# Running maxima of magnitudes on ScalarE, two loads on another queue, and X ahead of the constants

**Trace summary.** The page is one execution under the profiler, slowest core; times in us unless marked ns, Lnnn a source line. Parts: engine busy times, 40 slices in busy tenths (PEclk is TensorE's granted clock), DMA queues, the critical chain, the costliest instruction groups (busy, mean ns, idle before and its releaser), DMA issues.

```text
span 2891.5 us, 32461 instructions; the slowest of 8 cores (2882.5 to 2891.5 us)
## 1 busy us (share of the span) xinstructions
PE 2670.1 (92%) x10214; PEld 1163.2 (40%) x10214; DVE 1809.0 (63%) x2063; ACT 802.4 (28%) x998; POOL 63.8 (2%) x92
## 2 busy tenths in 40 slices
PE   5999999999989999998999999998988699899996
PEld 2445334334544433353434333454433244344443
DVE  3654655773485477566666888438367775766772
ACT  2331322451151156313313655115011110111100
POOL 0000000000000000000000000000000000000000
PEclk9999999999999999999999999999999899999998
DMA  5425525324424432255074222522231214224124
GB/s 173 117 74 171 164 83 194 110 65 161 146 88 164 149 88 74 89 195 182 30 240 131 74 73 78 158 92 74 95 124 59 73 66 153 95 81 146 51 88 153
DMA packets 96741, 333.88 MB, mean 115 GB/s; under 512 B 14400, under 2 KB 27456, under 8 KB 83776
## 3 DMA queue, kind: packets, MB, share of 16 engines
q1 hardware_dynamic: 89664, 306.64, 33.2%
q0 software_dynamic: 6912, 25.17, 2.2%
HBM read 273.03 MB, written 37.75 MB: 107 GB/s over the span
## 4 chain that ended last, share of the span: by engine, by line
PE 69%; DVE 13%; DVEq 6%; issue 5%; ACT 3%; DMA 3%; SPq 1%; ACTq 0%; POOL 0%; POOLq 0%
PE ps L475 16%; PE ps L554 12%; PE ps L941 11%; PE ps L538 8%; PE ps L518 8%; PE ps L953 4%; DVE am_t L1060 2%; PE ps L496 2%; DVEq L1071 2%; PE ps L545 2%; DVE prod L1069 2%; DVE acc_t L661 1%; ACT P L766 1%; PE ps L506 1%; DVE P L646 1%
## 5 line engine op out<-in xcount | busy, mean ns | idle before, releaser
L475 PE MATMUL ps<-X,wring 128*128 128x512 f32 x1280 | 561.3, 596 | 18.1 <-ACT X L727 18.1
L941 PE MATMUL ps<-z,gu 128*128 128x512 f16 x2048 | 467.9, 392 | 36.2 <-DVE gt L1045 24.0
L766 ACT ACTIVATE P<-ps,consts 128x1024 f32<-128x1024 f32 (+3 forms) x496 | 416.5, 879 | 223.3 <-PE ps L518 89.2
L554 PE MATMUL ps<-QA,wring 128*128 128x512 f32 x1024 | 452.0, 603 | 0.0
L538 PE MATMUL ps<-P,V 128*64 128x512 f32 (+3 forms) x1984 | 382.2, 496 | 44.3 <-DVE P L646 43.8
L518 PE MATMUL ps<-QA,K 64*128 64x512 f32 (+3 forms) x1984 | 381.0, 502 | 8.9 <-ACT P L766 7.5
L475 PEld LDWEIGHTS ps<-X,wring 128*128 128x128 f32 x1280 | 243.1, 191 | 328.4 <-issue 328.2
L941 PEld LDWEIGHTS ps<-z,gu 128*128 128x128 fp8e4 x2048 | 204.8, 101 | 300.2 <-issue 76.0
L554 PEld LDWEIGHTS ps<-QA,wring 128*128 128x128 f32 x1024 | 197.9, 194 | 258.3 <-issue 258.3
L518 PEld LDWEIGHTS ps<-QA,K 64*128 64x128 f32 x1984 | 167.6, 187 | 240.4 <-issue 229.9
L668 DVE TENSOR_TENSOR acc_t<-acc_t,P 128x1024 f32<-128x1024 f32 (+1 forms) x240 | 254.8, 1062 | 10.8
(11 more groups left out here) (115 smaller groups left out, 1845.1 us busy)
## 6 DMA issues: line engine op xcount, KB each, us to landing
wring<-wsl SPq DMA_DIRECT2D x80, 1024.0 KB, 7.5
wf<-wgu SPq DMA_DIRECT2D x128, 512.0 KB, 4.7
wf<-wdn SPq DMA_DIRECT2D x64, 512.0 KB, 4.1
gu<-qgu SPq DMA_DIRECT2D x64, 512.0 KB, 3.2
QA<-rot SPq DMA_DIRECT2D x256, 64.0 KB, 2.0
dnw<-qdn SPq DMA_DIRECT2D x16, 1024.0 KB, 4.8
X<-xL SPq DMA_DIRECT2D x16, 512.0 KB, 10.9
xn_scr<-X POOLq DMA_DIRECT2D x16, 512.0 KB, 3.1
```

The costliest lines, as they stand in the source:

```text
L475: mm = e.matmul(bank(k, u, b), ws[:, kc * 256 + b * 128:kc * 256 + b * 128 + 128], wx[:, kc * TW:(kc + 1) * TW], start=kc == 0, stop=kc == ...
L554: mm = e.matmul(bank(k, u, b), ws[:, kc * 256 + b * 128:kc * 256 + b * 128 + 128], k.QA[:, kc * TW:(kc + 1) * TW], start=kc == 0, stop=kc ...
L766: e.activation(halves(po, i.qoff, i.N), halves(slot(k, u), i.qoff, i.N), AF.Exp, bias=c_[:, 0:1], scale=0.125).then_inc(m["free%d" % (u % ...
L941: mm = e.matmul(bank(k, u, b), k.gu[:, o:o + 128], z[:, kc * TW:(kc + 1) * TW], start=kc == 0, stop=kc == NC - 1)
```

**Old kernel.**

| | before |
|---|---|
| time, median of 3 (range) | 2918.51 us (2906.11 to 2942.71) |
| profiled execution: its time, span of the slowest core | 2893.3 us, 2891.5 us |
| TensorE busy | 2670.1 us (92%) |
| VectorE busy | 1809.0 us (63%) |
| ScalarE busy | 802.4 us (28%) |
| chain of waits: PE, DVE, DVE's sequencer | 69%, 13%, 6% |

**Task.**

```python
xn = layernorm(x)
h = xn + global_latent_attn(rmsnorm(xn, norm1_w), ...)   # 16 heads, causal
s = h + local_gqa_attn(rmsnorm(h, norm2_w), ...)         # 16 heads, window 256
def bitlinear(a, w):     # per token: 127 / max|a|; per matrix: 1 / mean|w|, weights to -1, 0, 1
    return act_quant(a) @ weight_quant(w).T
g = silu(bitlinear(silu(bitlinear(xn, w_gate)) * bitlinear(xn, w_up), w_down))   # 1024 -> 4096 -> 1024
out = x + s * g
```

**Modification.** The maxima: ScalarE writes |x| of each pair of feature chunks to `ab` (events qa for xnf, ha for prod), and VectorE keeps a running maximum (qv, hv). The xF and sF loads (lx, ls) are issued by GpSimd in place of SyncE. The last down pair is split into two banks with their own events (dn, dne). The scaling at tile 1 is spread over its first eight steps. At the start X is loaded first on SyncE's queue, the constants on ScalarE's, and for tile 0 the squares go to QA and are summed by TensorE. The second norm's scale (lnv) is formed after the first pair of X is normalized.

```diff
@@ events, FFN tiles @@
             yield "G", t, i, next(use)
...
+            if i:
+                yield "hv", t, i - 1, None
             if t == 1 and i == 0:
+                yield "hv", 0, 15, None
                 yield "ht", 0, 0, next(use)
                 yield "hb", 0, 0, next(use)
-                for a in range(16):
-                    yield "hz", 0, a, None
+            if t == 1 and i < 8:
+                yield "hz", 0, 2 * i, None
+                yield "hz", 0, 2 * i + 1, None
             if t:
                 yield "hr", t - 1, i, None
+            if t + 1 < NT and 4 <= i < 8:
+                yield "qa", t + 1, i - 4, None
             yield "U", t, i, next(use)
+            if t + 1 < NT and 4 <= i < 8:
+                yield "qv", t + 1, i - 4, None
+            yield "ha", t, i, None
+            if i == 15 and t:
+                yield "hv", t, i, None
...
-                if i == 4:
-                    yield "qm", t + 1, 0, None
-                if i == 5:
+                if i == 9:
                     yield "qt", t + 1, 0, next(use)
-                if i == 6:
+                if i == 11:
                     yield "qb", t + 1, 0, next(use)
-                if 7 <= i < 11:
-                    yield "qz", t + 1, i - 7, None
+                if 12 <= i < 16:
+                    yield "qz", t + 1, i - 12, None
@@ sync_attention, load @@
         if n == 0:
+            load_slice(e, k, 0)
             e.dma_start(out=k.cs[:, :], in_=k.rope[0, 0]).then_inc(m["cs"], 16)
-            load_slice(e, k, 0)
@@ tensor_attention, lnst of tile 0 @@
+            for j in range(4):
+                e.wait_ge(m["lsq"], j + 1)
+                if j == 3:
+                    e.wait_ge(m["lns"], 3)
+                    for h in range(2):
+                        e.matmul(bank(k, u, 0), tb["mean"][:, :], k.rot[0][:, h * TW:(h + 1) * TW],
+                                 start=h == 0, stop=h == 1)
+                for h in range(2):
+                    o = j * 1024 + h * TW
+                    mm = e.matmul(bank(k, u, 1), tb["mean"][:, :], k.QA[:, o:o + TW],
+                                  start=j == 0 and h == 0, stop=j == 3 and h == 1)
@@ tensor_ffn, the last down pair @@
+    if what == "dne":
+        for kc in range(32):
+            mm = tensor_down(e, k, bank(k, u, 0), n, 4 * n + i, kc, 1)
+        mm.then_inc(m["full%d" % (u % 3)], 1)
@@ vector_ffn @@
-    if what == "qm":
-        e.wait_ge(m["xf"], 16 * (n + 1))
-        e.reduce_max(k.am1[:, 0:TW], by_column(k.xnf[:, :]), AX.X, apply_absolute_value=True).then_inc(m["am1"], 1)
+    if what == "qv":
+        e.wait_ge(m["abs"], ABS[("qa", n, i)])
+        if i:
+            e.tensor_tensor(k.am1[:, :], k.am1[:, :], k.ab[:, 0:TW], ALU.max)
+            e.drain()
+        e.tensor_tensor(k.am1[:, :], k.am1[:, :] if i else k.ab[:, 0:TW], k.ab[:, TW:2 * TW], ALU.max
+                        ).then_inc(m["abm"], 1)
+        e.drain()
+    if what == "hv":
+        e.wait_ge(m["abs"], ABS[("ha", n, i)])
+        if i == 0:
+            e.tensor_copy(k.am2[:, :], k.ab[:, :]).then_inc(m["abm"], 1)
+        else:
+            e.tensor_tensor(k.am2[:, :], k.am2[:, :], k.ab[:, :], ALU.max).then_inc(m["abm"], 1)
+        e.drain()
+        if i == 15:
+            e.tensor_tensor(k.am2[:, 0:TW], k.am2[:, 0:TW], k.am2[:, TW:2 * TW], ALU.max).then_inc(m["am2"], 1)
@@ vector_ffn, U @@
-        if i in MAX_ENDS:
...
-            op = e.reduce_max(k.am2[:, h:h + TW], by_column(k.prod[:, a * 1024:(i + 1) * 1024]), AX.X,
-                              apply_absolute_value=True)
@@ scalar_ffn @@
+    if what in ("qa", "ha"):
+        if what == "ha":
+            wait_free(e, k, USE[("U", n, i)])
+        else:
+            e.wait_ge(m["xf"], 16 * (n + 1))
+        if ABS[(what, n, i)] > 1:
+            e.wait_ge(m["abm"], ABS[(what, n, i)] - 1)
+        src = k.xnf if what == "qa" else k.prod
+        e.activation(k.ab[:, :], src[:, i * 1024:(i + 1) * 1024], AF.Abs).then_inc(m["abs"], 1)
@@ sync_ffn to gpsimd_ffn: lx and ls are issued by GpSimd @@
...
@@ programs @@
 def sync_program(e, k):
-    for name in k.tab:
-        e.dma_start(out=k.tb[name][:, :], in_=k.tab[name][:, :]).then_inc(k.sem["tabs"], 16)
...
 def scalar_program(e, k):
-    e.wait_ge(k.sem["tabs"], 128)
+    for name in k.tab:
+        e.dma_start(out=k.tb[name][:, :], in_=k.tab[name][:, :]).then_inc(k.sem["tabs"], 16)
```

More of the change, by code:

```diff
@@ L171, in events @@
         yield "lnw", 0, j, None
+        if j == 0:
+            yield "lnv", 0, 0, None
     for n in range(2 * NT):
@@ L235, in events @@
                         yield "lnx", t + 1, a, None
+                        if a == 0:
+                            yield "lnv", t + 1, 0, None
                     for a in range(3):
@@ L241, in events @@
                 if j == 0:
-                    yield "qm", 0, 0, None
+                    for a in range(4):
+                        yield "qa", 0, a, None
+                        yield "qv", 0, a, None
                 if j == 1:
@@ L256, in events @@
                     yield "ldn", 0, s, None
+                for s in range(2):
                     yield "lx", 0, s, None
                 yield "ls", 0, 0, None
+            if i:
+                yield "hv", t, i - 1, None
             if t == 1 and i == 0:
+                yield "hv", 0, 15, None
                 yield "ht", 0, 0, next(use)
                 yield "hb", 0, 0, next(use)
-                for a in range(16):
-                    yield "hz", 0, a, None
+            if t == 1 and i < 8:
+                yield "hz", 0, 2 * i, None
+                yield "hz", 0, 2 * i + 1, None
             if t:
                 yield "hr", t - 1, i, None
+            if t + 1 < NT and 4 <= i < 8:
+                yield "qa", t + 1, i - 4, None
             yield "U", t, i, next(use)
+            if t + 1 < NT and 4 <= i < 8:
[3 more added lines that the diff above has]
+                yield "hv", t, i, None
             s = 16 * t + i + 4
@@ L285, in events @@
                 yield "ldn", s // 4, s % 4, None
+                yield "ls", (s - 1) // 4, (s - 1) % 4, None
                 yield "lx", s // 4, s % 4, None
-                yield "ls", (s - 1) // 4, (s - 1) % 4, None
                 if j == 0:
@@ L297, in events @@
         yield "dn", NT - 1, j, next(use)
+        if j == 3:
+            yield "dne", NT - 1, j, next(use)
         if j < 2:
             yield "ldn", NT - 1, j + 2, None
-            yield "lx", NT - 1, j + 2, None
         if j < 3:
             yield "ls", NT - 1, j + 1, None
+        if j < 2:
+            yield "lx", NT - 1, j + 2, None
 EVENTS = list(events())
@@ L358, in acc_bank @@
     return k.ps[:, 3072 + b * 512:3072 + (b + 1) * 512]
+LNS = (0, 3, 9, 15, 21)
 SS_BANK = (0, 1, 0, 1, 1)
@@ L447, in tensor_attention @@
     if what == "lnst":
[L448 to L452, removed]
+        if n:
+            e.wait_ge(m["lns"], LNS[n + 1])
+            for b in range(2):
+                for h in range(2):
+                    mm = e.matmul(bank(k, u, b), tb["mean"][:, :], k.rot[b][:, h * TW:(h + 1) * TW],
+                                  start=h == 0, stop=h == 1)
+        else:
+            for j in range(4):
+                e.wait_ge(m["lsq"], j + 1)
+                if j == 3:
+                    e.wait_ge(m["lns"], 3)
+                    for h in range(2):
+                        e.matmul(bank(k, u, 0), tb["mean"][:, :], k.rot[0][:, h * TW:(h + 1) * TW],
+                                 start=h == 0, stop=h == 1)
+                for h in range(2):
+                    o = j * 1024 + h * TW
+                    mm = e.matmul(bank(k, u, 1), tb["mean"][:, :], k.QA[:, o:o + TW],
+                                  start=j == 0 and h == 0, stop=j == 3 and h == 1)
         mm.then_inc(m["full%d" % (u % 3)], 1)
@@ L573, in vector_attention @@
                             ).then_inc(m["lns"], 1)
+        if i and n:
             e.wait_ge(m["lsq"], 4 * n + i + 1)
@@ L576, in vector_attention @@
     if what == "lnst":
+        if n == 0:
+            e.wait_ge(k.sem["tabs"], 128)
         wait_full(e, k, u)
@@ L581, in vector_attention @@
         e.tensor_tensor(k.rec[:, TW:2 * TW], bank(k, u, 0), k.rec[:, 0:TW], ALU.mult).then_inc(m["free%d" % (u % 3)], 1)
+    if what == "lnv":
         e.tensor_tensor(k.var[:, :], k.var[:, :], k.rec[:, 0:TW], ALU.mult)
@@ L704, in scalar_attention @@
             wait_moved(e, k, 10 * n - 1)
-        if i > 1:
-            e.wait_ge(m["lns"], 6 * n + 2 * i - 2)
-        e.activation((k.sq if i else k.rot[1])[:, :], x_pair(k, n % 2, i), AF.Square).then_inc(m["lsq"], 1)
+        if i > 1 and n:
+            e.wait_ge(m["lns"], LNS[n] + 2 * i - 2)
+        sq = k.QA[:, i * 1024:(i + 1) * 1024] if n == 0 else (k.sq if i else k.rot[1])[:, :]
+        e.activation(sq, x_pair(k, n % 2, i), AF.Square).then_inc(m["lsq"], 1)
     if what == "lnst":
+        if n == 0:
```

(83 more changed lines are left out.)

**Predicted.** TensorE was taken to bound the kernel in the FFN. Idle time 50, clock 15, down-weight load 8, halved last pair 2 and start 9 sum to 84 us off 2918.5: 2834 us, range 2798 to 2868.

**Outcome.** Faster: a run takes 2.8% less time than it did.

The changed kernel takes 2821.86 us (median of 4 runs, 2820.53 to 2840.01) against 2912.31 us before (4 runs, 2900.05 to 2942.71): ratio 0.9722, 95% interval 0.9664 to 0.978. It is 2.8% faster, some 81 us. The ratio goes by the fast runs alone, so it gives less than the 90 us between the two medians.

A forecast was written before the change was run, and what follows sets the result against it.

The forecast's parts named there:

- main mechanism: FFN: VectorE's long maxima, 8.9 us of prod and 7.1 us of xnf, break TensorE's stream, which idles 75 us.
- Idle time: FFN, 1990 to 2645 us: with the maxima cut into pieces, about 50 of TensorE's 75 us idle go.
- The clock: FFN: a steadier TensorE stream holds the granted clock nearer 0.98, saving another 15 us of the 580 us busy.
- two long maxima back to back: FFN, step 4 of a tile: 8.9 us of prod and 7.1 us of xnf, while three PSUM pairs cover some 7 us.
- The queue at the end: End: the down-weight load no longer stands behind an x load that waits for an output store, saving 8 us.
- The halved last pair: End of the kernel: halving the last pair gives 2 us.
- The start: Start: X comes 3.8 us earlier, part of the mean sums moves under loads, two VectorE sums fall away: about 9 us.
- The named other side: FFN: per-step handshake over the single Abs buffer delays Silu and each of 64 steps by 1.5 us, ending at 2925 us.

**Why the prediction came out right.**

The predicted range around 2834 us (2798 to 2868) holds the measured 2822 us, and the direction and main mechanism were right. But that the sum of 84 us met the 84.6 us of core 0 is luck, through errors that cancel: from the first gate matmul to the end the change brought 90.6 us where 75 were forecast, and the start cost 7.4 us where 9 were to be gained.

**The main cause, shown.** VectorE's long maxima stopped TensorE: it ran out of PSUM pairs and of operands while VectorE sat in one instruction. With the maximum of prod put back in blocks of up to 8.9 us, and everything else as changed, the FFN stage (first gate matmul to the end) took 771 us instead of 721. With the maxima in pieces but all on VectorE, where VectorE (523 us) and ScalarE (86 us) were as busy as before (525 and 86 us), it took 730 us against 805 before; some 9 of these 76 us come from the loads moved to GpSimd, which that kernel keeps. So it is the length of the blocks, with the places of the events that follow them, and neither VectorE's total work nor, but for 9 us at most, the use of ScalarE, that mattered. VectorE was busy 65% of that stage before (524.72 of 808.2 us); its share gave no sign that it set the pace. The timeline of before shows one such block:

```profile
2275.76 8.37 PE L941 MATMUL ps<-z,gu 128*128 128x512 f16 x38
2277.46 1.22 DVE L1053 TENSOR_TENSOR prod<-ps,gt 128x1024 f32<-128x1024 f32 x1 [1.51 <-PE ps L941]
2278.84 8.84 DVE L1060 TENSOR_REDUCE am_t<-prod 128x512 f32<-128x5120 f32 x1 [0.15 <-DVE prod L1053]
2287.59 7.02 DVE L1025 TENSOR_REDUCE am_t<-xnf 128x512 f32<-128x4096 f32 x1
...
2294.76 1.09 PE L922 MATMUL ps<-tb_ident,am_t 128*128 128x128 f32 x4 [10.64 <-DVE am_t L1025]
```

TensorE has work until 2284.1 us, then stands 10.64 us: its next instruction in order is the transposes of a maximum that VectorE has not finished.

**Idle time, forecast 50 of 75 us to go.** Without the wait for the down weights, TensorE's waits in the FFN fell from 76.4 us to 17.9, by 58.5 us. (Of the 75 us, 4 lay in the attention, ahead of the FFN, and stayed.) The prediction left 7 us for the transposes at the start of tile 1 (measured 3.5 + 3.7 us) and some 6 us for tile 1's steps 4 to 7, where VectorE would have more than 6.9 us of work; behind them only one wait of 1.4 us for a multiply is left, at step 9, and waits of 4.4 us for evictions stand in tiles 2 and 3. It did not see 3.6 us at the head of tile 1, where the gate waits for the last rounding of xnf, moved to step 15 by the change.

**The clock, forecast 15 us.** The same 3129 matmuls were busy 709.6 us before and 684.7 us after, with the mean granted clock at 0.94 and 0.99 between the first and the last of them. That is 24.9 us, not 15. The 15 came without a working; the prediction's own 580 us of busy time, taken in proportion to a clock that goes from 0.93 to 0.98, would be an estimate of 28. How it is paid shows behind one gap of before, in which TensorE had stood for 4.06 us (windows; the first bracketed count is matmuls, the clock is the third figure from the end):

```profile
2181.99:2187.06 5.07, 5.07 (x13) 1.77 (x14) 3.89 (x4) 1.00 (x1) 0.00 (x0) 0.50 0.00 0
2187.06:2220.00 32.94, 32.38 (x149) 14.38 (x147) 20.12 (x13) 5.28 (x5) 0.00 (x0) 1.00 0.24 81
```

The first 13 matmuls ran at half the clock (0.50, the level of 1.2 GHz) and took 390 ns each; the 149 behind them, at the full clock, 217 ns each. With the blocks of prod put back, 16 of those 25 us came back with the waits.

**Which block costs.** The prediction named two long maxima back to back, of 8.9 and 7.1 us, against PSUM pairs that cover some 7 us. Put back alone, the xnf maximum of 7.1 us costs 3 us by the median, within the spread; prod's blocks cost 50, with no xnf block behind them. So they need not stand back to back, and the pairs cover more than 7 us, in line with an estimate from these rows: the 7.1 us block with the multiply before it and the rounding and the eviction behind it makes 10.2 us, and three pairs of 16 matmuls at 217 ns hold 10.4 us. What the two do together with transposes only one step behind them, and the sixteen scalings in a row, is the rest of the 73 us that the maxima bring; that rest was read from the waits of before (31.9 and 11.7 us) and not tried by itself.

**The queue at the end, forecast 8 us.** The mechanism was right: the down-weight load stood behind an x load that waited for a store, and 9.0 us of waiting and 2.2 us of slower matmuls behind it went (226 matmuls in 51.2 us before, in 48.9 after). With the x and s loads alone back on SyncE the wait was 9.1 us again and the stage 9 us longer: 13 us longer up to the last matmul, 4 us shorter behind it. The prediction did not see these 4 us.

**The halved last pair, forecast 2 us: hidden by the moved loads.** From the last matmul to the end takes 15.0 us instead of 12.8. But with the x and s loads alone back on SyncE, and the last pair still halved, it took 10.6 to 12.4 us on the eight cores (median 11.4) against 12.8 to 12.9 before. So the halving is worth some 1.4 us, and the loads on GpSimd take 3.5 us away again. The larger part of that is GpSimd's closing drain (line, engine's sequencer and operation, count: duration in ns, start), before, with the loads back on SyncE, and after:

```profile
L1278 POOLq DRAIN  x1: 3986/3986/3986, 2887.3 to 2887.3; - x1
L1356 POOLq DRAIN  x1: 4067/4067/4067, 2817.8 to 2817.8; - x1
L1358 POOLq DRAIN  x1: 6681/6681/6681, 2800.0 to 2800.0; - x1
```

The other engines' last events stand behind it (at 2806.9 us after), so it ends the kernel, and it lasted as long on all eight cores. The rest, about 1 us, is the s load of the first half: GpSimd issued it behind the store of the pair before, and VectorE waited 6.70 us for it:

```profile
2786.53 0.54 POOL L1189 DMA_DIRECT2D sF<-s_scr  x1
2792.73 0.69 DVE L1138 TENSOR_TENSOR sF<-sF,gt 128x512 f32<-128x512 f32 x1 [6.70 <-DMA sF<-s_scr]
...
2794.11 0.68 DVE L1135 TENSOR_TENSOR gt<-ps,td 128x512 f32<-128x512 f32 x1
```

The second half, whose last matmul ended at 2791.9 us, then stood behind the first on VectorE until 2794.11 us.

**The start, forecast 9 us gained: the failed step.** The prediction moved the constants out of X's way and took it that they would still be there in time. The DMA issues after, core 0 (KB, us from issue to landing), show otherwise:

```profile
tb_mask_diag<-mask_diag ACTq DMA_DIRECT2D x1, 64.0 KB, 4.4
...
tb_mean<-mean ACTq DMA_DIRECT2D x1, 64.0 KB, 11.9
...
tb_norm_w<-norm_w ACTq DMA_DIRECT2D x2, 4.0 KB, 19.4
```

Before, on SyncE ahead of X, each of them took 1.8 to 2.9 us. X did come earlier and ScalarE's squares were done by 15.5 us, but TensorE waits for all eight constants and stood until 26.1 us, though the sums need only one of them, `tb_mean`, which landed near 14.4 us. With the constants alone put back on SyncE ahead of X, the first projection started at 31.5 to 33.8 us instead of 44.6 to 46.4: the rest of the new start was worth some 4 us over before, and the way the constants were issued cost 13; whether by the other queue or by the place beside X was not tried apart. The Trainium skill, page "DMA: Bandwidth & Descriptors", section "Issuing engines are not separate DMA queues", says that transfers started by different engines run on the same 16 DMA engines and interleave; the trace is in line with that, since 4 KB issued on ScalarE's queue took 19.4 us beside X, the rope table and the weights.

**The named other side, a handshake over the single Abs buffer** that would delay each of 64 steps by 1.5 us (96 us, which on top of 2834 would be 2930, not the 2925 given), did not show: the running maxima waited 4.3 us in all for ScalarE's magnitudes, and multiplies waited 3.5 us for Silu.

**What to carry to other kernels.**

An engine at 65% of a stage can still set its pace: compare its longest unbroken block, with the work that must follow it before a pair comes free, to the work that the PSUM pairs ahead of TensorE hold (here 10.2 us against 10.4 cost next to nothing, and blocks of 8.9 us cost 50), and cut what exceeds it; here cutting, with the events placed anew, was worth some 65 us (76 less 9 for the moved loads, an estimate) with no work taken off the engine. A small load that everything waits for should not land among large ones, and a wait for all constants makes the last of them the price of the first. When a prediction meets the measured total, check it stage by stage: here the idle time and the clock brought some 18 us more than forecast, and the start lost 7 us where 9 were to be won.

**What was unexpected of the hardware.**

A maximum of magnitudes over 1024 elements per partition (two values for each of 512 columns) took 1240 ns, 1.21 ns per element, where the one over 5120 (ten values for each) took 8882 ns, 1.73 ns per element: five short ones are 6.2 us. With the running maxima of 0.69 us for each, VectorE's total came out as before.

GpSimd's drain at the end of the kernel grows with the DMAs that it has issued: 3986 ns after 48, 4067 ns after 49 (the loads back on SyncE) and 6681 ns after 81, some 82 ns for each. In this kernel nothing runs beside it, so each load moved to GpSimd's queue adds that to the time.
